# A four-layer graph network on one core: tables cleared in a later block, features split in four steps, edge twins compared by shift, node networks on pairs of tiles, a hidden layer activated in halves

## The chip, the core and the metric

The kernel runs on one core of one Trainium2 chip. The time is the device time of one execution, in microseconds (us). TensorE (PE in the rows) multiplies, and its weight loads are shown apart as PEld; VectorE is DVE, ScalarE is ACT, GpSimd is POOL, and SyncE (SP) issues most DMAs. Engines run side by side and meet at semaphores.

## What is computed

12,500 nodes with 32 features, 400,000 edges sorted by target, four layers that share one pattern:

```
x = x + L0(relu(layernorm(x)))     # edge networks both ways, summed per node, then a node network
x = x + L1(relu(layernorm(x)))     # segment_sum(h[src] * weight, dst)
x = x + L2(relu(layernorm(x)))     # (1 + eps) * h + segment_sum(h[src], dst)
x = x + L3(relu(layernorm(x)))     # two graph convolutions: h @ W1, then @ W2, each a segment sum, normed by degree
L0: flow = relu(relu([x_dst, x_src, edge_attr] @ W1 + b1) @ W2 + b2), forward and backward weights
    out  = relu(relu([fwd_agg, bwd_agg] @ W1n + b1n) @ W2n + b2n)
```

## The kernel before

The names of the parts, with the lines of the profile:

**First block (L206 to L262).** VectorE makes constants. ScalarE's queue fetches the first target of each of 625 chunks of 640 edges (L244), writes them to memory (L249) and reads them back on all partitions (L251), and VectorE turns them to f32 as `base` (L235). SyncE writes zeros from the tile `zero` (L213) to seven tables of 1.6 MB (L259), to the tails of five feature tables (L261) and to one more (L262), and waits until all have landed. A block ends when all engines are done, and only then does the next begin.

**Second block (L297 to L400).** SyncE loads the edge lists `src_i` and `dst_i` and the features `xb` (L300 to L304), then biases and weights. VectorE waits for the loads, takes the layer norm (L169 to L179, result `hb`), waits until ScalarE's queue has stored `hb` (L335), splits it into three bf16 parts `hp` with `split_parts` (L189: cast, subtract, cast, subtract, cast; the remainder is kept in place), and computes where each edge goes. There each edge of a group of `CHUNK` = 5 is compared with each earlier one of the group (L378 to L382): ten pairs, two instructions each, over 625 elements that lie five places apart.

**Edge stage (L565 to L1190).** 49 spans of 25 units. A unit is 4 tiles of 128 edge cells (the last unit of a span has 2). Per unit TensorE runs, in this order written out by hand in `period`: `first_layer` (L1093, into `p_hidden`), `gather` of the next unit (L1086), in 13 of 25 units the counting and near look-up of one chunk (L1035, L1042, L1058), `second_layer` (L1099 puts the bias into `p_flow`, L1102 multiplies `hidden` tile by tile), `look_up` two units ahead (L1074), and `add_up` of the unit before (L1120, L1124, L1125). ScalarE's order per unit is `activate` (L906, `hidden` from `p_hidden` with a bias, one instruction for 512 columns), `copy_tall` (L912), in chunk units `taken` (L925) and `raw` (L935), then `copy_flow` (L944, L945), `rec` (L918) and the counts (L953). VectorE adds up (L832, L833, L836), splits the flow (L816, L819, L822), builds one-hot tiles (L782, L791, L801) and, in alternate units, works on chunks (L730, L738 or L746, L749, L752); once per span it computes indices (L765, L772, L773). The semaphore `a_hidden` counts the activations and `second_layer` waits for it once, ahead of its first tile. Before its first chunk VectorE also clears `total` (L877), 128 x 9506 f32, and GpSimd's scatters (L705) wait for VectorE's `to_row`.

**Rest.** A block that sums up; `node_mlp` (L1499) for L0's node network, which is called again for L3's; `weighted_sum` for L1; `counted_sum` three times (L2, and both sums of L3). The two kinds of sum begin with `split_parts`; in `counted_sum` for 14 blocks of nodes first, then for the other 84, and TensorE waits for each (L2062).

`node_mlp` goes over 25 turns of 4 tiles of 125 nodes, in a loop of 5 turns. A turn is: VectorE copies columns (L1534), TensorE transposes four tiles (L1564), VectorE copies features (L1538), TensorE multiplies by w1 (L1570), ScalarE activates (L1553), TensorE multiplies each tile by w2 (L1577), VectorE takes the result (L1542). The three steps of TensorE are staggered over neighbouring turns.

## Time and profile before

| | us |
|---|---|
| median of 3 runs | 9328.88 (9318.22 to 9331.82) |
| the profiled execution | 9329.05 |
| its span, first to last instruction | 9327.2 |
| TensorE busy | 8379.2 (90%), 93277 instructions |
| VectorE busy | 6418.3 (69%) |
| ScalarE busy | 4634.2 (50%) |
| GpSimd busy | 3251.4 (35%) |

The busy shares are averages over stages of different kinds, so each stage is read by itself: a view by windows gives what each engine does in a stretch and TensorE's granted clock (1.00 is 2.4 GHz, 0.50 is 1.2 GHz). In a timeline row the columns are start, duration, engine, line, operation and shapes, and in brackets how long the engine was idle before and what released it. Matmul rows overlap each other: the distance between two starts says more than a duration.

### The profile page before, as it was taken

Reading aid. Unit: us, or ns where it says so; the run is one execution under the profiler, and the core shown is the slowest. Engines: PE = TensorE matmul, PEld = TensorE weight load, DVE = VectorE, ACT = ScalarE, POOL = GpSimd, SP = SyncE. Lnnn points to the kernel's source line nnn. Section 1 sums busy time; section 2 is a strip of 40 time slices with the busy share of each in tenths; the row PEclk is TensorE's granted clock in tenths of the full one; section 3 lists DMA queues with packets and bytes.
Section 4 is the critical chain, followed back from the end, with each engine's and each line's share of the span. In section 5 each row is a group of like instructions: output and inputs, shape, how many; then the busy total and the mean of one; then the engine's idle time right before and its main releaser. Section 6 shows DMA issues by size and latency. Waiting matters only on the chain. (4 is left out here: it accounts for less than half of the span.)

```text
span 9327.2 us, 292454 instructions
## 1 busy us (share of the span) xinstructions
PE 8379.2 (90%) x93277; PEld 7029.9 (75%) x93277; DVE 6418.3 (69%) x15976; ACT 4634.2 (50%) x11254; POOL 3251.4 (35%) x3133
## 2 busy tenths in 40 slices
PE   0999999999999999999999995699996995997897
PEld 0777777777777777777777772588885995995797
DVE  5898999898998989999989982889887002001101
ACT  0677777777777777777777770344442000000000
POOL 0666666566666656666666620000000000000000
PEclk9999999999999999999999995799998997996898
DMA  5676666666676666666666731444443885883786
GB/s 142 178 188 180 186 180 190 181 181 178 180 188 180 185 176 193 180 184 179 192 179 184 189 105 30 125 134 141 136 136 110 295 294 190 294 294 104 235 294 230
DMA packets 1216785, 1707.27 MB, mean 183 GB/s; under 512 B 397357, under 2 KB 931869, under 8 KB 1212702
## 3 DMA queue, kind: packets, MB, share of 16 engines
q1 hardware_dynamic: 959896, 1472.75, 53.4%
q10 hardware_dynamic: 155458, 135.01, 5.5%
q0 software_dynamic: 100000, 81.80, 3.0%
q8 instruction: 731, 11.98, 0.5%
q14 instruction: 700, 5.73, 0.2%
HBM read 1272.19 MB, written 416.81 MB: 181 GB/s over the span
## 5 line engine op out<-in xcount | busy, mean ns | idle before, releaser
L705 POOL DMA_INDIRECT records<-raw,to_row x3125 | 3250.5, 1040 | 2170.6 <-DVE to_row L752 1313.8
L1102 PE MATMUL p_flow<-w,hidden 128*128 128x64 f32 x9604 | 1348.6, 284 | 73.1 <-ACT hidden L906 17.4
L953 ACT ACTIVATE counted<-p_count 128x512 fp8e4<-128x512 f32 x2401 | 1366.5, 616 | 21.1 <-PE p_count L1120 12.7
L1102 PEld LDWEIGHTS p_flow<-w,hidden 128*128 128x128 f32 x9604 | 1179.6, 193 | 254.6 <-ACT hidden L906 166.9
L1125 PE MATMUL p_fwd<-parts 128*96 128x272 bf16 x4802 | 1338.0, 280 | 0.0
L1120 PE MATMUL p_count<-parts,from_hot 128*128 128x256 bf16 x4802 | 1313.7, 274 | 7.0 <-DVE parts L822 4.0
L1093 PE MATMUL p_hidden<-tall,w_stack 80*128 80x512 f32 (+1 forms) x2450 | 1254.2, 593 | 36.2 <-issue 36.2
L1086 PEld LDWEIGHTS p_tall<-identity,rec 128*80 128x80 f32 x4802 | 554.0, 119 | 672.0 <-issue 664.9
L1124 PE MATMUL p_bwd<-parts,from_hot 128*128 128x113 bf16 x4802 | 1032.5, 215 | 0.0
L906 ACT ACTIVATE hidden<-p_hidden,b 128x512 f32<-128x512 f32 x1225 | 831.5, 679 | 375.0 <-PE p_hidden L1093 359.4
L832 DVE TENSOR_TENSOR total<-p_bwd,total 128x388 f32<-128x388 f32 x1225 | 677.4, 553 | 310.2 <-PE p_fwd L1125 222.9
L801 DVE TENSOR_TENSOR parts<-offset_b,info 128x1088 bf16<-128x1088 bf16 x1225 | 867.9, 709 | 0.0
L1764 DVE TENSOR_TENSOR l_to_hot<-offset_b,l_info 128x3808 bf16<-128x3808 bf16 x343 | 731.7, 2133 | 67.6 <-PE l_p_sum L1880 67.5
L1086 PE MATMUL p_tall<-identity,rec 128*80 128x128 f32 x4802 | 735.8, 275 | 0.5 <-issue 0.5
L912 ACT ACTIVATE tall<-p_tall 80x512 f32<-80x512 f32 x1225 | 702.6, 574 | 4.6 <-PE p_tall L1086 4.1
L1880 PE MATMUL l_p_sum<-l_to_hot,l_parts 128*96 128x272 bf16 x4802 | 697.5, 287 | 0.0
L2041 PE MATMUL l3a_p_wide<-l3a_piece,l3a_parts 128*97 128x272 fp8e4 x4802 | 568.9, 281 | 95.0 <-DVE l3a_parts L196 95.0
L1125 PEld LDWEIGHTS p_fwd<-parts 128*96 128x96 bf16 x4802 | 600.4, 125 | 59.6
L2041 PE MATMUL l_p_wide<-l_piece,l_parts 128*97 128x272 fp8e4 x4802 | 569.2, 281 | 83.3 <-DVE l_parts L196 83.3
L944 ACT ACTIVATE parts<-p_flow 128x256 bf16<-128x256 f32 x1225 | 461.2, 377 | 365.8 <-PE p_flow L1102 362.9
L2041 PEld LDWEIGHTS l3a_p_wide<-l3a_piece,l3a_parts 128*97 128x97 bf16 x4802 | 556.1, 126 | 96.1 <-issue 95.5
L2041 PEld LDWEIGHTS l_p_wide<-l_piece,l_parts 128*97 128x97 bf16 x4802 | 556.2, 126 | 84.6 <-issue 83.8
(226 smaller groups left out, 14679.7 us busy)
## 6 DMA issues: line engine op xcount, KB each, us to landing
dst_row<-in_dst SPq DMA_DIRECT2D x625, 320.0 KB
l_piece<-counts SPq DMA_DIRECT2D x343, 476.0 KB
l3a_piece<-counts SPq DMA_DIRECT2D x343, 476.0 KB, 4.4
l3b_piece<-counts SPq DMA_DIRECT2D x343, 476.0 KB, 4.4
counts<-counted SPq DMA_DIRECT2D x1176, 136.0 KB
l_src_row<-src_rows SPq DMA_DIRECT2D x343, 448.0 KB, 4.5
src_row<-src_rows SPq DMA_DIRECT2D x1176, 128.0 KB
rec<-records SPq DMA_DIRECT2D x49, 2550.0 KB
```

The lines of the kernel that those rows point to most:

```text
L705: nc.gpsimd.indirect_dma_start(out=records[z.k], out_offset=bass.IndirectOffsetOnAxis(ap=to_row[z.k][:, m, t:t + 1], axis=0), in_=raw[r][: ...
L801: nc.vector.tensor_tensor(parts[q][:, 0:cells_in(u), 0:WINDOW].rearrange("p b (n w) -> p b n w", w=2), offset_b[:, :].rearrange("p (n w) - ...
L906: nc.scalar.activation(hidden[q][:, 0:width], p_hidden[:, 0:width], ACT.Relu, bias=b1[:, 0:1]).then_inc(a_hidden, 1)
L953: nc.scalar.activation(counted[r][:, 2 * n:2 * n + 2, 0:MAIN], p_count[n][:, :].rearrange("p (b w) -> p b w", b=2), ACT.Copy, saturate=Tru ...
L1086: last = nc.tensor.transpose(p_tall[0:FEED, i * P:(i + 1) * P], rec[z.k][:, i, u * REC:u * REC + FEED], identity[:, :])
L1093: nc.tensor.matmul(p_hidden[:, 0:width], w_stack[:, :], tall[q][:, 0:width], start=True, stop=True).then_inc(s_hidden, 1)
L1102: last = nc.tensor.matmul(p_flow[:, i * 2 * D:(i + 1) * 2 * D], hidden[q][:, i * P:(i + 1) * P], w2[:, :], start=False, stop=i == cells_in ...
L1120: counting = nc.tensor.matmul(p_count[i // 2][:, (i % 2) * MAIN:(i % 2 + 1) * MAIN], from_hot[q][:, i, :], parts[q][:, i, 0:MAIN], start=T ...
L1124: nc.tensor.matmul(p_bwd[:, i * TAILED:(i + 1) * TAILED], from_hot[q][:, i, :], parts[q][:, i, tailed], start=True, stop=True)
L1125: last = nc.tensor.matmul(p_fwd[0:ALL, 0:WINDOW], parts[q][:, i, forward], parts[q][:, i, 0:WINDOW], start=u == 0 and i == 0, stop=u == UN ...
L1764: nc.vector.tensor_tensor(to_hot[(k + u) % 2][:, :, :].rearrange("p b (n w) -> p b n w", w=2), offset_b[:, :].rearrange("p (n w) -> p n w" ...
L2041: last = nc.tensor.matmul(p_wide[k][0:SPLIT, 0:WINDOW], parts[:, q * PIECE + b, :], piece[q][:, b, :], start=q == 0 and b == 0, stop=q == ...
```

## The change

Six edits:

1. The zero writes leave the first block. `zero` is set in the second block, and SyncE issues the writes behind the loads and ahead of the weights; the wait for them stands at the block's end, and on ScalarE's queue ahead of the store of `hb`.
2. `split_parts` takes the remainder's place as an argument and has four steps: the lowest part is written by the second subtraction. In the second block the remainder goes to `xc0`, so `hb` stays whole and the wait for its store goes.
3. Twins are compared by shift: for shift 1 to 4, all edges of a group that have one so many places ahead of them, in two instructions each.
4. `total` is cleared by GpSimd ahead of its first scatter.
5. `activate` works in halves of a unit, two instructions of 256 columns, and `second_layer` waits ahead of each half.
6. `node_mlp` puts two tiles side by side: weights of twice the rows and columns with zeros off the diagonal, two transposes, one product with 250 columns and two second products a turn. Six weight loads in place of three, behind a wait for two clears.

```diff
-        def split_parts(step, parts, feat, blocks):
-            for n in range(PARTS):
-                part = parts[:, blocks, n * D:(n + 1) * D]
-                step(nc.vector.tensor_copy(part, feat[:, blocks, :]))
-                if n < PARTS - 1:
-                    step(nc.vector.tensor_tensor(feat[:, blocks, :], feat[:, blocks, :], part, ALU.subtract))
+        def split_parts(step, parts, feat, blocks, rest):
+            high, mid, low = (parts[:, blocks, n * D:(n + 1) * D] for n in range(PARTS))
+            step(nc.vector.tensor_copy(high, feat[:, blocks, :]))
+            step(nc.vector.tensor_tensor(rest[:, blocks, :], feat[:, blocks, :], high, ALU.subtract))
+            step(nc.vector.tensor_copy(mid, rest[:, blocks, :]))
+            step(nc.vector.tensor_tensor(low, rest[:, blocks, :], mid, ALU.subtract))
...
                         sp.dma_start(xb[0:REST, FULL_BLOCKS, :], a["x"][FULL_BLOCKS * P:n_nodes]).then_inc(loaded, DMA)
...
+                        sp.wait_ge(z_ready, 1)
+                        tables = [(t, D) for t in (fwd_sum, fwd_general, bwd_general)] + list(zip(sums, widths))
+                        for table, w in tables:
+                            sp.dma_start(table.rearrange("(p r) c -> p (r c)", p=P), zero[:, 0:FILL * w]).then_inc(filled, DMA)
...
                         sp.wait_ge(stored, 2 * DMA)
+                        sp.wait_ge(filled, DMA * (len(tables) + len(feats) + 1))
...
                         act.wait_ge(ready, 2)
+                        act.wait_ge(filled, DMA * (len(widths) + 3 + len(feats) + 1))
                         act.dma_start(feats[4].rearrange("(b p) f -> p b f", p=P), hb[:, :, :]).then_inc(stored, DMA)
-                        act.wait_ge(stored, DMA)
...
-                        dve.wait_ge(stored, DMA)
...
-                        split_parts(step, hp, hb, slice(0, BLOCKS))
+                        split_parts(step, hp, hb, slice(0, BLOCKS), scratch0[2])
...
-                        for t in range(1, CHUNK):
-                            for e in range(t):
-                                twin = same_bin[e % 2][:, :]
-                                step(nc.vector.tensor_tensor(twin, in_chunks[:, :, t], in_chunks[:, :, e], ALU.is_equal))
-                                step(nc.vector.scalar_tensor_tensor(out=spots[:, :, t], in0=twin, scalar=float(SLOTS), in1=spots[:, :, t], op0=ALU.mult, op1=ALU.add))
+                        for shift in range(1, CHUNK):
+                            twin = same_bin[:, 0:NC * (CHUNK - shift)].rearrange("p (n t) -> p n t", t=CHUNK - shift)
+                            step(nc.vector.tensor_tensor(twin, in_chunks[:, :, shift:CHUNK], in_chunks[:, :, 0:CHUNK - shift], ALU.is_equal))
...
+                    nc.gpsimd.memset(total[:, :], 0.0).then_inc(p_total, 1)
...
-                    nc.vector.memset(total[:, :], 0.0).then_inc(v_init, 1)
...
-                        nc.scalar.activation(hidden[q][:, 0:width], p_hidden[:, 0:width], ACT.Relu, bias=b1[:, 0:1]).then_inc(a_hidden, 1)
+                        for at in halves(u):
+                            nc.scalar.activation(hidden[q][:, at], p_hidden[:, at], ACT.Relu, bias=b1[:, 0:1]).then_inc(a_hidden, 1)
...
-                        reach(pe, a_hidden, j + 1)
                         for i in range(cells_in(u)):
+                            if i % (cells_in(u) // 2) == 0:
+                                reach(pe, a_hidden, j * 2 + (i // (cells_in(u) // 2) + 1))
```

How the order moves at three places. First TensorE in a unit of the edge stage, from the near look-up to the next unit's look-up, before and now:

```order
L1058 MATMUL p_flow<-near,near_hot 128x32 x4
L1099 MATMUL p_flow<-b,ones 128x256 [waits act_flow]
L1102 MATMUL p_flow<-w,hidden 128x64 [waits act_hidden]
L1102 MATMUL p_flow<-w,hidden 128x64 x3
L1074 MATMUL p_tall<-hp,src_hot 128x32 [waits act_tall,dve_hot]
```

```order
L1060 MATMUL p_flow<-near,near_hot 128x32 x4
L1101 MATMUL p_flow<-b,ones 128x256 [waits act_flow]
L1105 MATMUL p_flow<-w,hidden 128x64 [waits act_hidden]
L1105 MATMUL p_flow<-w,hidden 128x64
L1105 MATMUL p_flow<-w,hidden 128x64 [waits act_hidden]
L1105 MATMUL p_flow<-w,hidden 128x64
L1076 MATMUL p_tall<-hp,src_hot 128x32 [waits act_tall,dve_hot]
```

The third tile has a wait of its own; nothing else moved.

Second, VectorE in the second block, from the norm's last step to the first step after the split (`n0_stored` is the store of `hb`):

```order
L179 TENSOR_SCALAR hb<-xc 128x3136 [waits n0_v]
L196 CAST hp<-hb 128x98x32 [waits n0_v,n0_stored]
L198 TENSOR_TENSOR hb<-hb,hp 128x3136 [waits n0_v]
L196 CAST hp<-hb 128x98x32 [waits n0_v]
L198 TENSOR_TENSOR hb<-hb,hp 128x3136 [waits n0_v]
L196 CAST hp<-hb 128x98x32 [waits n0_v]
L360 CAST span_at<-span_i 128x49 [waits n0_v,n0_made]
```

```order
L179 TENSOR_SCALAR hb<-xc 128x3136 [waits n0_v]
L195 CAST hp<-hb 128x98x32 [waits n0_v]
L196 TENSOR_TENSOR xc<-hb,hp 128x3136 [waits n0_v]
L197 CAST hp<-xc 128x98x32 [waits n0_v]
L198 TENSOR_TENSOR hp<-xc,hp 128x98x32 [waits n0_v]
L356 CAST span_at<-span_i 128x49 [waits n0_v,n0_made]
```

One step and the wait for the store are gone.

Third, TensorE in the loop of the first node network:

```order
L1564 MATMUL p_t_mlp<-identity,cols_mlp 64x125 x4
L1561 REGISTER_ALU
L1564 MATMUL p_t_mlp<-identity,cols_mlp 64x125 x4
L1570 MATMUL p_h_mlp<-feat_mlp,w_mlp 64x500
L1561 REGISTER_ALU
L1564 MATMUL p_t_mlp<-identity,cols_mlp 64x125 x4
L1570 MATMUL p_h_mlp<-feat_mlp,w_mlp 64x500
L1577 MATMUL p_o_mlp<-w_mlp,hid_mlp 125x32 x4
```

```order
L1573 MATMUL p_t_mlp<-identity,cols_mlp 128x125 x2
L1570 REGISTER_ALU
L1573 MATMUL p_t_mlp<-identity,cols_mlp 128x125 x2
L1580 MATMUL p_h_mlp<-feat_mlp,w_mlp 128x250
L1570 REGISTER_ALU
L1573 MATMUL p_t_mlp<-identity,cols_mlp 128x125 x2
L1580 MATMUL p_h_mlp<-feat_mlp,w_mlp 128x250
L1587 MATMUL p_o_mlp<-w_mlp,hid_mlp 125x64 x2
```

The steps and their stagger are the same, with half the instructions or half the columns in each.

## Rows read from the trace of the kernel before

**Rows 1.** By windows: us, busy of PE, PEld, DVE, ACT, POOL, clock, DMA

```profile
0.00:35.40 35.40, 0.00 (x0) 0.00 (x0) 6.69 (x20) 0.02 (x2) 0.64 (x6) 1.00 0.82 337
...
220.00:5604.00 5384.00, 5249.72 (x56650) 4128.55 (x56647) 4898.58 (x14378) 3963.31 (x9963) 3245.51 (x3120) 0.98 0.66 179
...
5691.00:5829.00 138.00, 115.69 (x350) 64.69 (x350) 27.94 (x75) 16.80 (x25) 0.00 (x0) 0.50 0.00 0
```

**Rows 2.** Waits: who waited for whom; us in total, times, longest

```profile
PEld p_flow L1102 <- ACT hidden L906: 166.9, 498, 0.5
...
PE p_flow L1102 <- ACT hidden L906: 17.4, 50, 0.4
```

**Rows 3.** Timeline of TensorE, a unit without a chunk, then one with

```profile
3019.49 0.28 PE L1099 MATMUL p_flow<-b,ones 3*128 3x256 bf16 x1
3019.89 1.11 PE L1102 MATMUL p_flow<-w,hidden 128*128 128x64 f32 x8
...
3024.20 0.28 PE L1099 MATMUL p_flow<-b,ones 3*128 3x256 bf16 x1
3024.41 1.10 PE L1102 MATMUL p_flow<-w,hidden 128*128 128x64 f32 x8
```

**Rows 4.** Timeline of ScalarE in the same unit, and in a short unit

```profile
3019.16 0.69 ACT L906 ACTIVATE hidden<-p_hidden,b 128x512 f32<-128x512 f32 x1 [0.26 <-PE p_hidden L1093]
...
3021.04 0.38 ACT L944 ACTIVATE parts<-p_flow 128x256 bf16<-128x256 f32 x1 [0.71 <-PE p_flow L1102]
...
5597.75 0.47 ACT L906 ACTIVATE hidden<-p_hidden,b 128x256 f32<-128x256 f32 x1
```

**Rows 5.** Timeline of VectorE: starts of two units, the second behind the indices

```profile
3022.54 0.56 DVE L832 TENSOR_TENSOR total<-p_bwd,total 128x388 f32<-128x388 f32 x1 [0.23 <-PE p_fwd L1125]
...
3074.83 0.56 DVE L832 TENSOR_TENSOR total<-p_bwd,total 128x388 f32<-128x388 f32 x1
```

**Rows 6.** Timeline of the first and second block

```profile
20.34 0.49 DVE L235 CAST base<-base_i 128x625 f32<-128x625 int32 x1 [11.92 <-DMA base_i<-chunk_bases]
35.39 0.36 SPq L300 DMA_DIRECT2D src_i<-in_src_tiles  x1
...
57.38 0.44 SPq L318 DMA_DIRECT2D b_rows<-b_p  x1
...
58.83 1.18 SPq L321 DMA_DIRECT2D b<-b_rows  x4
```

**Rows 7.** Timeline of VectorE in the second block

```profile
85.86 1.79 DVE L196 CAST hp<-hb 128x3136 bf16<-128x3136 f32 x1 [10.82 <-DMA feats<-hb]
...
117.40 3.41 DVE L375 TENSOR_TENSOR spot<-spot,span_at 128x3120 f32<-128x3120 f32 x1
120.84 1.28 DVE L381 TENSOR_TENSOR same_bin<-bins 128x625 bf16<-128x625 bf16 x1
```

**Rows 8.** Timeline of the edge stage's start

```profile
172.33 7.98 DVE L877 MEMSET total<- 128x9506 f32 x1 [1.95 <-issue]
...
183.76 0.56 DVE L738 TENSOR_SCALAR near_hot<-dst_row,compare 128x640 bf16<-128x640 int32 x1 [1.01 <-DMA dst_row<-in_dst]
...
186.50 1.12 POOL L705 DMA_INDIRECT records<-raw,to_row  x1 [150.75 <-DVE to_row L752]
```

**Rows 9.** Timeline of one step of the first node network's loop

```profile
5704.15 1.01 PE L1564 MATMUL p_t_mlp<-identity,cols_mlp 125*64 125x125 f32 x4 [0.79 <-DVE cols_mlp L1534]
5705.10 1.93 PE L1570 MATMUL p_h_mlp<-feat_mlp,w_mlp 64*64 64x500 f32 x2
5706.95 1.88 PE L1577 MATMUL p_o_mlp<-w_mlp,hid_mlp 64*125 64x32 f32 x8
...
5709.40 0.66 DVE L1538 COPY feat_mlp<-p_t_mlp 64x500 f32<-64x500 f32 x1
...
5709.63 1.01 PE L1564 MATMUL p_t_mlp<-identity,cols_mlp 125*64 125x125 f32 x4 [0.79 <-DVE cols_mlp L1534]
```

**Rows 10.** Timeline of TensorE, second wait at the start of a counted sum

```profile
7219.02 13.81 PE L2041 MATMUL l_p_wide<-l_piece,l_parts 128*97 128x272 fp8e4 x98 [7.40 <-DVE l_parts L196]
```

More of the change, by code:

```diff
@@ L252, in _ @@
                     act.wait_ge(spanned, 2 * DMA)
-                @block.sync
-                def _(sp):
-                    sp.wait_ge(z_ready, 1)
-                    tables = [(t, D) for t in (fwd_sum, fwd_general, bwd_general)] + list(zip(sums, widths))
-                    for t, w in tables:
-                        sp.dma_start(t.rearrange("(p r) c -> p (r c)", p=P), zero[:, 0:FILL * w]).then_inc(filled, DMA)
-                    for t in feats:
-                        sp.dma_start(t[n_nodes:BLOCKS * P], zero[0:BLOCKS * P - n_nodes, 0:D]).then_inc(filled, DMA)
-                    sp.dma_start(near_rows[BLOCKS * P:ROWS].rearrange("(p r) c -> p (r c)", p=P), zero.ap().bitcast(BF16)[:, 0:(FILL - BLOCKS) * ALL]).then_inc(filled, DMA)
-                    sp.wait_ge(filled, DMA * (len(tables) + len(feats) + 1))
         with ExitStack() as c:
@@ L1575, in second_product @@
                                 pe.sem_inc(s_turn, 1)
-                                for q in range(QUAD):
-                                    last = nc.tensor.matmul(p_o[u % 2][:, q * D:(q + 1) * D], hid[u % 2][:, q * LANES:(q + 1) * LANES], w2_s[:, :],
+                                for q in range(PAIRS):
+                                    last = nc.tensor.matmul(p_o[u % 2][:, q * 2 * D:(q + 1) * 2 * D], hid[u % 2][:, q * LANES:(q + 1) * LANES], w2_s[:, :],
                                                             start=True, stop=True)
```

82 lines of the change are left out of this document (49 added, 33 removed).

## The prediction, as it was made before the changed kernel ran

> **What bounds the kernel now.** I read the view by windows first, because the stages differ [rows 1]. Until 35.4 us no engine computes much: VectorE is busy for 6.69 us, while DMA is at 0.82. In the edge stage (220 to 5604 us, 58% of the time) TensorE is busy for 5249.72 of 5384 us at a clock of 0.98, and VectorE for 4898.58 (91%), so TensorE bounds it with VectorE close behind. The first node network takes 138 us at a clock of 0.50, with TensorE busy for 115.69.
>
> Then I read what TensorE still waits for in the edge stage. The waits name one partner: the weights of the second layer wait for ScalarE's `hidden` 498 + 50 = 548 times [rows 2]. What such a wait costs is the distance between the starts of the bias matmul and of the second layer [rows 3]: 0.40 us where no chunk lies between, 0.21 us where one does. So 0.19 to 0.20 us are lost in 548 units, some 11 of 25 in each of the 49 spans.
>
> Outside that stage everything is a chain: VectorE waits 11.92 us for `base_i`, the second block begins at 35.39 us though VectorE was done at 20.83 [rows 6], and it waits 10.82 us for a store [rows 7].
>
> **First block: -23 us.** Without the zero writes it ends with `base`, now cast at 20.34 us [rows 6]. Its chain is fetch, small write, wide read. The fetch was over at about 5.5 us, before the writes had begun to matter. A small write with a free queue takes 58.83 - 57.38 = 1.45 us [rows 6], so the wide read can begin at 7.0. It is 312 KB; taking 4.5 us (a 448 KB load of the weighted sum, by the page's list of DMA issues), it lands at 11.5, the cast ends at 12.0, and 0.6 us later the second block begins, at 12.6 where it was 35.4. Ends: if the read lands as late as before, the block begins at 21.4 (-14); if it takes 3 us, at 11.1 (-24). I take -23, since nothing is left that it could queue behind.
>
> **Second block: -23 us.** Its loads are issued ahead of the zero writes on the same queue, so I let VectorE's norm begin as long after the block's start as before. VectorE sets `zero` while it waits for the loads. The writes took some 30 us in the first block; here they run beside the norm, the split and all that follows, over 90 us of VectorE. What is queued behind them (weights, `near_rows`, the store of `hb`) has no reader before the block's end. That cover is why I cost the moved writes at nothing; if loads and writes shared the DMA engines evenly, the loads would be late by up to the time of a table or two, some 4 to 8 us (30 / 7 is 4.3 a table). The wait of 10.82 us goes, and one cast of 1.79 us [rows 7]. Nothing else is late: the split reads `hb`, which is there.
>
> Twins: twenty steps of 1.28 + 0.03 us are 26.1 us. A step has 625 elements, 2.0 ns each, where L375 does 3120 in 3.41 us, 1.09 ns each [rows 7]. The shifts handle 2500, 1875, 1250 and 625 elements in the same ten times 625. If only the last stays at 2.0 ns, the cost is 2 x (5625 x 1.09 + 1.28) + eight gaps = 15.1 us: -11. Ends: every element at 2.0 ns saves only gaps, -1; every one at 1.09 gives -12. I take -10.5, as long runs are what L375 has. The Trainium skill, page "SBUF — State Buffer", section "Door 1: The DMA port swizzle", says that accesses that cross to a new 16-byte line each time pay a penalty; twins 20 bytes apart do, and runs of two or more do less. By that rule the sum is the same 15 us, by the pessimist's reading of the row alone 25 us.
>
> Sum of the second block: -10.8 - 1.8 - 10.5 = -23.
>
> **`total` on GpSimd: 0.** VectorE's first chunk waits for `dst_row` anyway until 183.76 us, and the first scatter starts at 186.50; GpSimd, idle since the block before, can begin the clear by 172.33 at the latest, when VectorE did [rows 8]. It hides if it takes less than 14 us; VectorE's took 7.98 us. No row shows a large clear on GpSimd; its small `iota` rows grow by 0.8 ns an element, which would make 8 us. At twice or three times that, 0 to +8. Nor is there a gain, since the landing of `dst_row` stays.
>
> **Hidden layer in halves: -78 us.** The 512-column activation takes 0.69 us, one of 256 columns 0.47 [rows 4], so the first half is ready 0.21 us sooner, just what is lost [rows 3]. The second is ready by 0.94 us at the latest; TensorE wants it two tiles (half of 1.1 us) after the first, at about 0.52 + 0.45 = 0.97. So 548 x 0.20 = 110 us are on offer. ScalarE pays up to 2 x 0.47 - 0.69 = 0.25 us a unit, queued ahead of `tall`, which the next look-up waits for; ScalarE sits idle for 0.71 us before L944 in this unit [rows 4], which carries it.
>
> VectorE is what comes next. Before L832, the first step of its unit, a typical idle time is 0.23 us; but behind the indices, once a span, it starts without any [rows 5], and so it does over the last units of a span. TensorE takes 0.20 us less there and is then held by VectorE. I give up 3 of 11 units in each span: 49 x 8 x 0.20 = 78 us. Ends: all of it, -110; half the units lost, -50. The new wait within the layer costs me nothing: `add_up` has such a wait ahead of its third tile and TensorE goes on there without a break.
>
> **Node networks: -97 us.** A step of the loop lasts 5709.63 - 5704.15 = 5.48 us [rows 9]: transposes 0.95, first product 1.85, second product and the way back over VectorE 2.68, of which 0.79 is idle. Four transposes at 0.21 become two, but their weights have twice the columns, which I charge with 0.1: -0.3. The first product has half the columns: 1.85 is 2 x 0.83 and overhead, so -0.8; less 0.1 for its wider weights. The second has four instructions fewer of 0.21: -0.84. Together -1.85 to -2.0 a turn, and the features' copy (0.66 us, half the columns, perhaps 0.40) stands twice in five turns on the path, another -0.1: about -2.04 a turn, -51 for 25 turns, -102 for both networks. Each pays for three more weight loads of 0.6 us each and the clears ahead of them: +2.5, twice. Sum -97; ends -80 (nothing from the copy, wider weights shown twice) and -115.
>
> **Splits in the sums: -8 us.** TensorE waits for the second split of a counted sum [rows 10], which loses a cast of 84 blocks (1.56 us) and one of 14 blocks (0.40): -2.0, three times; the weighted sum loses 1.8.
>
> **Sum.** -23 - 23 - 78 - 97 - 8 = -229. The profiled execution took 9329.05 us, 0.17 over the median of 9328.88, so both give **9100 us**, 2.5% less.
>
> **Rivals.**
> - *VectorE takes ScalarE's place in the edge stage* (or the second half is late): TensorE gains 0 to 0.05 us a unit. For it: VectorE at 91%, and units without any slack [rows 5]. Against: 0.23 us of idle in the others. 9100 + 65 = 9165, between 9150 and 9178.
> - *The node networks warm up.* TensorE is busy for 115.69 of 138 us there and has a clock of 0.50 [rows 1], so being busy was not enough; with 128 rows and columns in use it could be. Of the new turn of 3.4 us TensorE holds about 2.5; at 2.4 GHz half of that goes: 50 x 1.25 = 62 us, 9038. The Trainium skill, page "TensorE: Matmul & The Clock Gate", section "What's actually happening", has the clock throttled by default and released by activity; by that rule the network would have run at the higher clock already, and the row disagrees.
> - *The new wait breaks TensorE's flow (slower).* Its place is ahead of the third tile of the second layer, in all 1225 units; the value waited for comes out of register arithmetic. The bias matmul, which has such a wait, starts 0.2 us late after the transposes. At 0.2 us a unit it costs 245 us and takes away the 78: 9100 + 78 + 245 = 9423. It decides from (229 - 78) / 1225 = 0.12 us a unit. Against: the break-free waits in `add_up`.
> - *The zero writes delay the loads or a reader:* +8 to +20, inside the range.
>
> **How the numbers follow.** Forecast 0.66, VectorE as bound 0.19, warm networks 0.09, broken flow 0.04, all else 0.02. The forecast's own ends add up to 9060 to 9150. To hold 8 in 10 the range goes from 9045 to 9165: it leaves out the warm networks, the flow and half of the VectorE case. A measurement of this kernel tells 0.2% (19 us) from no change; broken flow ends slower, and the rest faster: faster 0.94, same 0.02, slower 0.04.
>
> **What would show it.** Right: the second block begins near 12.6 us; VectorE's first cast of the split follows the norm at once; eight twin steps sum to 15 us; L1105 starts 0.21 us after L1101 in all units; VectorE's idle before its first step of a unit shrinks to about 0.1; a network takes some 87 us at 0.50. Wrong: a gap inside L1105, `tall` waited for by L1076, GpSimd's first scatter late, a network at 1.00 or no shorter than 100 us.

## The result, and the profile after

The changed kernel takes 9019.83 us (median of 3 runs, 9007.98 to 9037.5) where the kernel before takes 9328.88: ratio 0.9674, 95% interval 0.9652 to 0.9696, so 309 us or 3.3% less. The forecast was 9100 us, 229 less. The profiled execution took 9037.5 us (span 9035.7), the slowest of the three, so the profiles differ by 291.5 us of span. I cut both spans at the first and last instruction of each stage on TensorE:

| stretch | before, us | after, us | difference | forecast |
|---|---|---|---|---|
| start to the edge stage's first second layer | 220.3 | 176.8 | -43.5 | -46 |
| edge stage | 5377.5 | 5364.3 | -13.2 | -78 |
| the two node networks, and the load ahead of each | 133.5 + 131.7 + 97.1 + 35.4 | 74.1 + 83.6 + 100.2 + 36.6 | -103.2 | -97 |
| weighted sum | 1228.0 | 1106.9 | -121.1 | 0 |
| the splits ahead of the sums and in them | | | -8.9 | -8 |
| all else | | | -1.6 | 0 |

Two lines are far off, on opposite sides: the edge stage gave 13 us instead of 78, and the weighted sum, in which the change touches only the split ahead of its loop, gave 121 us that I had no term for. The 13 us are the low end: TensorE's edge stage with the same executed instructions took 5338 to 5378 us in the six profiled executions of the changed kernel and its padded copies (middle 5347, so some 30 us less than before), and 5376 to 5378 us in the three of the kernel before.

By windows, the changed kernel's edge stage, first network, weighted sum and second network (columns as in [rows 1]):

```profile
176.80:5541.00 5364.20, 5266.46 (x56621) 4154.32 (x56619) 4899.77 (x14363) 4166.77 (x11180) 3229.74 (x3120) 0.98 0.67 180
5641.20:5715.30 74.10, 56.58 (x200) 46.52 (x200) 20.58 (x72) 11.75 (x25) 0.00 (x0) 0.52 0.00 0
...
5787.90:6894.80 1106.90, 1104.58 (x20213) 991.50 (x20209) 1103.08 (x1075) 573.46 (x1077) 0.00 (x0) 1.00 0.45 147
...
8274.40:8358.00 83.60, 67.18 (x200) 40.09 (x200) 19.25 (x72) 11.76 (x25) 0.00 (x0) 0.50 0.00 0
```

The weighted sum before, in the same view:

```profile
5901.00:7132.00 1231.00, 1137.84 (x20284) 1020.89 (x20285) 1106.81 (x1076) 572.79 (x1078) 0.00 (x0) 0.95 0.43 135
```

TensorE was busy for 1138 of 1231 us at a clock of 0.95, and is now busy without a break at 1.00. The timeline of TensorE before shows a gap like this one 22 times, once for each jump back of the stage's loop, 3.5 to 4.5 us each and 90 us in all. Behind a gap the matmuls are longer for a while (L1869 takes 0.53 us instead of 0.35), and the granted clock reads 0.50 there (6027 to 6030 us) and 1.00 ahead of the gap (6018 to 6021 us):

```profile
6021.93 0.97 PE L1880 MATMUL l_p_sum<-l_to_hot,l_parts 128*96 128x272 bf16 x7
6026.56 1.28 PE L1861 MATMUL l_p_got<-l_hp,l_src_hot 128*128 128x32 bf16 x42 [3.66 <-DVE l_src_hot L1758]
6027.69 0.53 PE L1869 MATMUL l_p_got<-l_parts,l_minus 128*128 128x448 bf16 x1
```

The profile blames VectorE, but the list of DMA queues has another difference. Packets, MB and share of queue 8 (`instruction`, the program's own code) over this stage before:

```profile
q8 instruction: 215, 3.52, 1.2%
```

and after:

```profile
q8 instruction: 16, 0.26, 0.1%
```

A packet is 16 KB (3.52 MB / 215). Before, the code came anew in each iteration, nine or ten packets a time; after, only in the first, and 6 more behind the loop. That became the first thing to test.

The edge stage. Groups of the changed kernel's page (busy, mean ns of one, idle time before, what ended it); the waits of [rows 2] have nearly gone:

```profile
L1105 PE MATMUL p_flow<-w,hidden 128*128 128x64 f32 x9604 | 1348.3, 283 | 8.1 <-ACT hidden L908 0.3
...
L1105 PEld LDWEIGHTS p_flow<-w,hidden 128*128 128x128 f32 x9604 | 1179.3, 193 | 158.6 <-ACT hidden L908 19.5
...
L908 ACT ACTIVATE hidden<-p_hidden,b 128x256 f32<-128x256 f32 (+1 forms) x2450 | 1018.5, 467 | 393.8 <-PE p_hidden L1095 377.3
```

Where had the gain gone? I summed the distances between starts over 1191 units, from the timeline. From the bias matmul to the second layer: 352.7 us before, 258.1 after, 95 less, nearly the 110 that were on offer. From the look-up (L1076) to `add_up` (L1123): 372.1 before, 426.6 after, 54.5 more. (Some 15 more are lost among the count and `near` matmuls.) A unit without a chunk before:

```profile
3019.74 0.58 ACT L912 ACTIVATE tall<-p_tall 80x512 f32<-80x512 f32 x1
...
3020.84 0.46 PE L1074 MATMUL p_tall<-hp,src_hot 128*128 128x32 bf16 x12
...
3021.14 0.27 PE L1120 MATMUL p_count<-parts,from_hot 128*128 128x256 bf16 x1
```

and after:

```profile
2968.04 0.28 PE L1101 MATMUL p_flow<-b,ones 3*128 3x256 bf16 x1
...
2968.25 1.10 PE L1105 MATMUL p_flow<-w,hidden 128*128 128x64 f32 x8
2968.44 0.59 ACT L914 ACTIVATE tall<-p_tall 80x512 f32<-80x512 f32 x1
...
2969.19 0.46 PE L1076 MATMUL p_tall<-hp,src_hot 128*128 128x32 bf16 x12
...
2969.71 0.28 PE L1123 MATMUL p_count<-parts,from_hot 128*128 128x256 bf16 x1
```

The second layer starts at once (0.21 us). But `tall` ended 0.52 us ahead of the look-up before and 0.16 us ahead of it now. The look-up itself isn't late (0.95 us behind the second layer's start before, 0.94 now); what follows it is: `add_up` starts 0.52 us behind it instead of 0.30. Between them the program has five waits and two register sums. My reading: TensorE's sequencer stands at the look-up's wait until `tall` is there, and has too little lead left to get through the waits behind it in time. All units of the changed kernel, ordered by that lead, agree: where `tall` ended 0.1 to 0.2 us ahead of the look-up (405 units) `add_up` started 0.38 us behind the look-up on average, where it ended 0.7 to 0.8 us ahead (484 units) 0.30 us. Before, `tall` was at least 0.5 us ahead in all units but one.

The prologue, timeline of the changed kernel; the answers to [rows 6 to 8]:

```profile
9.80 0.49 DVE L233 CAST base<-base_i 128x625 f32<-128x625 int32 x1 [4.78 <-DMA base_i<-chunk_bases]
...
10.79 0.42 SPq L289 DMA_DIRECT2D src_i<-in_src_tiles  x1
...
33.38 3.42 DVE L169 TENSOR_REDUCE mean<-xb 128x98 f32<-128x3136 f32 x1
...
54.27 1.79 DVE L195 CAST hp<-hb 128x3136 bf16<-128x3136 f32 x1
...
87.41 2.76 DVE L376 TENSOR_TENSOR same_bin<-bins 128x2500 bf16<-128x2500 bf16 x1
...
101.80 1.28 DVE L377 SCALAR_TENSOR_TENSOR spot<-same_bin,spot 128x625 f32<-128x625 bf16 x1
...
126.36 8.02 POOL L715 MEMSET total<- 128x9506 f32 x1 [115.23 <-POOLq L286]
...
139.90 0.55 DVE L740 TENSOR_SCALAR near_hot<-dst_row,compare 128x640 bf16<-128x640 int32 x1 [10.95 <-DMA dst_row<-in_dst]
...
142.64 1.13 POOL L706 DMA_INDIRECT records<-raw,to_row  x1 [8.25 <-DVE to_row L754]
```

The second block begins at 10.79 us (before 35.39), the split follows the norm without a wait, the eight twin steps take 15.4 us, and the clear of `total` on GpSimd, 8.02 us, ends at 134.38 us, 8.25 us before the first scatter starts. The norm does start later behind the block's start, 22.59 us instead of 18.90. Of these 3.7 us, 3.5 lie in the issue of the last large load:

```profile
37.36 14.20 SPq L304 DMA_DIRECT2D xb<-in_x  x1
```

in the kernel before, and in the changed one, with the first zero write behind it:

```profile
12.81 17.74 SPq L293 DMA_DIRECT2D xb<-in_x  x1
...
31.18 0.38 SPq L299 DMA_DIRECT2D fwd_sum<-zero  x1
```

So the delay was there before the first zero write was issued, and the writes didn't make it. What did is open.

One turn of each node network's loop (the first network from 5646.44, the second from 8314.03):

```profile
5646.44 0.65 PE L1573 MATMUL p_t_mlp<-identity,cols_mlp 125*128 125x125 f32 x2 [0.79 <-DVE cols_mlp L1543]
5646.88 1.05 PE L1580 MATMUL p_h_mlp<-feat_mlp,w_mlp 128*128 128x250 f32 x2
5647.73 0.94 PE L1587 MATMUL p_o_mlp<-w_mlp,hid_mlp 128*125 128x64 f32 x4
...
5649.46 0.65 PE L1573 MATMUL p_t_mlp<-identity,cols_mlp 125*128 125x125 f32 x2 [0.79 <-DVE cols_mlp L1543]
...
8314.03 0.60 PE L1573 MATMUL p_t_mlp<-identity,cols_mlp 125*64 125x125 f32 x2 [0.69 <-DVE cols_mlp L1543]
8314.55 1.20 PE L1580 MATMUL p_h_mlp<-feat_mlp,w_mlp 64*128 64x250 f32 x2
8315.68 1.10 PE L1587 MATMUL p_o_mlp<-w_mlp,hid_mlp 128*125 128x64 f32 x4
...
8317.47 0.60 PE L1573 MATMUL p_t_mlp<-identity,cols_mlp 125*64 125x125 f32 x2 [0.69 <-DVE cols_mlp L1543]
```

A turn is 3.02 us in the first and 3.44 in the second, where it was 5.48 [rows 9] and 5.38. The clock reads 0.50 in the second network, the lower level throughout, and 0.52 in the first, which had one stretch at the higher level near its end (two turns of 2.52 and 2.16 us instead of 2.98 and 3.02). And the second wait of a counted sum, the answer to [rows 10]:

```profile
6980.76 13.91 PE L2051 MATMUL l_p_wide<-l_piece,l_parts 128*97 128x272 fp8e4 x98 [5.81 <-DVE l_parts L198]
```

### The profile page after: what moved, and what is told of

It reads as the page before. It is cut to its first block and busy times, and to the rows that moved or that the text cites. A ratio compares the mean times of both kernels' runs of the same rounds, so it can differ in the third digit from the quotient of the medians.

```text
span 9035.7 us, 295269 instructions
## 1 busy us (share of the span) xinstructions
PE 8259.5 (91%) x92977; PEld 6989.5 (77%) x92977; DVE 6380.7 (71%) x15959; ACT 4832.2 (53%) x12479; POOL 3243.7 (36%) x3134
## 5 line engine op out<-in xcount | busy, mean ns | idle before, releaser
L1105 PE MATMUL p_flow<-w,hidden 128*128 128x64 f32 x9604 | 1348.3, 283 | 8.1 <-ACT hidden L908 0.3
L1123 PE MATMUL p_count<-parts,from_hot 128*128 128x256 bf16 x4802 | 1318.0, 274 | 23.7 <-issue 7.9
L1105 PEld LDWEIGHTS p_flow<-w,hidden 128*128 128x128 f32 x9604 | 1179.3, 193 | 158.6 <-ACT hidden L908 19.5
L908 ACT ACTIVATE hidden<-p_hidden,b 128x256 f32<-128x256 f32 (+1 forms) x2450 | 1018.5, 467 | 393.8 <-PE p_hidden L1095 377.3
L1890 PE MATMUL l_p_sum<-l_to_hot,l_parts 128*96 128x272 bf16 x4802 | 668.7, 279 | 0.0
L2051 PE MATMUL l3b_p_wide<-l3b_piece,l3b_parts 128*97 128x272 fp8e4 x4802 | 568.3, 280 | 41.3 <-DVE l3b_parts L198 41.3
```

The lines of the kernel that those rows point to most:

```text
L908: nc.scalar.activation(hidden[q][:, at], p_hidden[:, at], ACT.Relu, bias=b1[:, 0:1]).then_inc(a_hidden, 1)
L1105: last = nc.tensor.matmul(p_flow[:, i * 2 * D:(i + 1) * 2 * D], hidden[q][:, i * P:(i + 1) * P], w2[:, :], start=False, stop=i == cells_in ...
L1123: counting = nc.tensor.matmul(p_count[i // 2][:, (i % 2) * MAIN:(i % 2 + 1) * MAIN], from_hot[q][:, i, :], parts[q][:, i, 0:MAIN], start=T ...
L2051: last = nc.tensor.matmul(p_wide[k][0:SPLIT, 0:WINDOW], parts[:, q * PIECE + b, :], piece[q][:, b, :], start=q == 0 and b == 0, stop=q == ...
```

## The experiments

The kernel before ran again beside each group: medians 9327.8 (first group), 9322.5 (second), 9346.9 (third), 9313.8 (single run, fourth). Each summary gives the stage on which it turns; stages are cut as above. The weighted sum is taken from the first to the last of its summing matmuls here: 1223 us before, 1102 after.

**First group: where the code lies, the halves undone, fewer waits.** The padding stands in the edge stage's general path, which the data never take:

```diff
-                    both_paths(pe, all_fit, lambda: pe.sem_inc(g_turn, 1), general)
+                    def padded():
+                        for _ in range(64):
+                            pe.sem_inc(g_turn, 1)
+                        general()
+                    both_paths(pe, all_fit, lambda: pe.sem_inc(g_turn, 1), padded)
```

*after_pad64.* 

> The changed kernel with 64 more instructions on TensorE, in a branch of the program that is never taken and that stands ahead of the weighted sum. They are not executed; they only move the code behind them by 64 x 64 bytes = 4 KB. In the program's code the weighted sum's loop on TensorE is 1719 instructions, 110,016 bytes; with the 64 added it lies across eight pieces of 16 KB (the size of the instruction queue's packets in the trace), in the changed kernel across seven, in the kernel before across eight. Theory (the weighted sum gained 121 us because its loop is no longer fetched anew in every iteration): the stage takes 1228 us again instead of 1107, instruction packets in it rise from 16 to about 215, TensorE has 22 gaps of about 4 us at the loop's end, and the whole takes 9020 + 121 = 9141 us. Rival (the gain came from the new split, or from where data lie): nothing moves, 9020 us.

Measured: 9019.36 us, 16 packets, weighted sum 1102 us. Nothing moved: my theory's own expectation missed.

*before_pad112* (the same in the kernel before, 112 instructions). 

> The kernel before with 112 more instructions on TensorE, in the same branch that is never taken: 7 KB, after which the weighted sum's loop lies across seven pieces of 16 KB. Nothing that is executed changes. Theory (code placement): the weighted sum falls from 1228 to 1107 us, its instruction packets from 215 to about 16, the whole from 9329 to 9208 us. Rival (the gain belongs to an edit of the change): 9329 us.

Measured: 9358.15 us, ratio 1.0032 (1.0020 to 1.0045); 214 packets. This missed as well, but not as the rival would have it: the weighted sum took 1255 us instead of 1223, with two gaps an iteration instead of one, for instructions that nobody executes. So place does matter, and my map of places was wrong.

*after_one_hidden* undoes the halves:

```diff
-                        for at in halves(u):
-                            nc.scalar.activation(hidden[q][:, at], p_hidden[:, at], ACT.Relu, bias=b1[:, 0:1]).then_inc(a_hidden, 1)
+                        width = cells_in(u) * P
+                        nc.scalar.activation(hidden[q][:, 0:width], p_hidden[:, 0:width], ACT.Relu, bias=b1[:, 0:1]).then_inc(a_hidden, 1)
...
+                        reach(pe, a_hidden, j + 1)
                         for i in range(cells_in(u)):
-                            if i % (cells_in(u) // 2) == 0:
-                                reach(pe, a_hidden, j * 2 + (i // (cells_in(u) // 2) + 1))
```

> The changed kernel with the hidden layer whole again (one activation of 512 columns, one wait), all else as changed. Theory (the halves take 96 us off the wait for the hidden layer and give back 83 us elsewhere in the unit): the edge stage goes from 5364 to 5377 us. Without the halves' 200 and more instructions TensorE's code moves, and the weighted sum's loop lies across eight pieces again: 1107 to 1228 us. Together 9020 + 13 + 121 = 9154 us. Rival, as I had forecast: the halves are worth 78 us in the edge stage and nothing outside it, 9098 us.

Measured: 9043.81 us, ratio 0.9699 (0.9683 to 0.9715) against 0.9673 for the change. The halves are worth 24 us, in line with the edge stage's 13 to some 30 and far from my 78. The weighted sum stayed at 1102 us, so that half of the expectation missed with the same wrong map.

*after_fewer_waits:*

```diff
                         reach(pe, v_split, j + 1)
-                        reach(pe, v_from, j + 1)
-                        reach(pe, v_to, j + 1)
-                        reach(pe, v_total, j * 3)
```

Of the waits for VectorE, `v_split` stays and comes last: VectorE finishes what the three others wait for ahead of the split's third step, in its own order. So no matmul can have been held for what the three wait for, only by the time that it takes TensorE to go through them.

> The changed kernel without three of the waits ahead of TensorE's add_up (for VectorE's from_hot, to_hot and total of the same or an earlier unit); VectorE finishes all three, in its own order, before the third step of the split, for which TensorE still waits. 64 instructions in the branch that is never taken keep the weighted sum's loop in seven pieces. Theory (since the halves, `tall` is ready only as the look-up begins, so TensorE's sequencer reaches the waits and register sums behind the look-up too late): the distance from the look-up's start to add_up's start, 0.30 us before and up to 0.5 us now, goes back to 0.30 in most units, 54 us less in the edge stage at most and 25 at least, 8966 to 8995 us. Rival (VectorE's split or ScalarE's evictions end last there): 9020 us.

Measured: 9119.06 us, ratio 0.9775 (0.9759 to 0.9792), and inside it two opposite things: the edge stage fell to 5282.9 us (from 5364, or from the 5346 that the same stage took in after_pad64), and the weighted sum rose to 1263 us with 213 packets. The place again.

**Second group: the map corrected.** With starts counted from the beginning of TensorE's code, modulo 16 KB, the loop had been fetched once at 2816, 6400 and 6912, and always at 1088, 2240 and 10304. I now put it at 4800 each time.

*before_pad170.* 

> The kernel before with 170 instructions in TensorE's branch that is never taken. The five runs so far fit a code placement whose 16 KB pieces begin 2.2 to 2.8 KB later than I counted them: the weighted sum's loop was fetched once (15 or 16 packets) where it starts 2816, 6400 or 6912 bytes into my pieces, and in every iteration (213 or 214) at 1088, 2240 and 10304. With 170 it starts at 4800, in the middle of the good stretch. Theory (placement alone, corrected for that offset): 16 packets in the stage, 1102 us instead of 1223, the whole 9328 - 121 = 9207 us. Rival (the kernel before has something else that makes its loop fetch): 9328 us or more, 214 packets.

Measured: 9209.23 us, ratio 0.9874 (0.9858 to 0.9891). The kernel before, with not one executed instruction changed, is 113 us faster. Its weighted sum by windows, then the instruction queue over the same stretch:

```profile
5908.00:7012.00 1104.00, 1102.65 (x20178) 990.31 (x20174) 1099.44 (x1071) 570.66 (x1075) 0.00 (x0) 1.00 0.46 146
```

```profile
q8 instruction: 16, 0.26, 0.1%
```

Busy without a break at 1.00, as in the changed kernel. So the weighted sum's gain (1223 to 1103 us here) comes from place alone, and no edit of the change makes them as such.

*fewer_waits_pad104.* 

> The changed kernel without the three waits ahead of add_up, again, with 104 instead of 64 instructions in the branch never taken, so that the weighted sum's loop starts at 4800 too. Theory (placement): the edge stage stays at 5283 us, the weighted sum takes 1102 instead of 1263 us with 16 packets, the whole 9119 - 160 = 8959 us, which beats both kernels. Rival (the slower weighted sum has to do with the waits that were left out): 9119 us.

Measured: 8962.21 us, ratio 0.9616 (0.9600 to 0.9632), faster than both kernels. The edge stage:

```profile
176.20:5463.50 5287.30, 5211.62 (x56622) 4123.22 (x56619) 4875.28 (x14363) 4134.00 (x11180) 3264.47 (x3120) 0.99 0.67 183
```

From look-up to `add_up` the 1191 units now sum to 379.1 us (426.6 in the changed kernel, 372.1 before), and 992 of them have the distance of 0.28 to 0.32 us (591, 1019). VectorE's and ScalarE's work is the same. So the loss lay in the waits that TensorE's sequencer goes through: the 407 units with `tall` 0.1 to 0.2 us ahead now average 0.31 us, as the 548 units with the smallest lead did before.

*fewer_waits_one_hidden* (both edits above). 

> The same without the three waits, and with the hidden layer whole again (weighted sum's loop at 4800). It tells what the halves are worth where TensorE's sequencer has less to do behind the look-up. Theory (the halves give back their gain because the sequencer comes late behind the look-up, which only the halves make it): leaving the three waits out gives next to nothing without the halves, 5370 us falls to 5360 to 5365 in the edge stage and the whole is 9034 to 9039 us, so that the halves are now worth 75 to 80 us against fewer_waits_pad104. Rival (three waits fewer shorten every unit, with halves or without): 5370 - 63 = 5307 us, the whole 8981 us, and the halves stay worth 24 us.

Measured: 9034.6 us, ratio 0.9694 (0.9678 to 0.9710). Without the halves the three waits are worth 9 us; with them 57. That is what the reading by `tall`'s lead asks for: with one activation the lead is 0.5 us or more, and the waits cost little. And with the waits out, the halves are worth 9034.6 - 8962.2 = 72 us, near the 78 I had forecast for them.

*fewer_waits_loop16:*

```diff
-LOOP = 4
+LOOP = 16
```

> As fewer_waits_pad104, but with 16 spans instead of 4 in an iteration of the edge stage's loop on every engine: the loop jumps back once instead of ten times (143 instructions in the branch never taken keep the weighted sum's loop at 4800). Each span that ends an iteration took 6 to 8 us more than the others, and the one behind it 2 to 3 us more. Theory (the jump back costs TensorE a wait for its code and then some time at the lower clock): nine jumps fewer by 8 to 10 us each, 72 to 90 us, 8959 - 80 = 8879 us. Rival (the cost comes from something that the spans do every fourth time, or straight code has to be fetched at the same price): 8959 us.

Measured: 8884.0 us, ratio 0.9531 (0.9515 to 0.9546), 78 us less. The edge stage:

```profile
176.60:5385.30 5208.70, 5162.92 (x56623) 4089.71 (x56619) 4880.03 (x14363) 4129.28 (x11180) 3239.74 (x3120) 1.00 0.68 185
```

What a jump back costs is to be seen in the changed kernel's timeline of TensorE, at the end of an iteration:

```profile
1178.63 0.28 PE L1128 MATMUL p_fwd<-parts 128*96 128x272 bf16 x1
1181.56 1.12 PE L1095 MATMUL p_hidden<-tall,w_stack 80*128 80x512 f32 x2 [2.65 <-issue]
...
1185.37 0.24 PE L1060 MATMUL p_flow<-near,near_hot 126*128 126x32 bf16 x3 [1.36 <-issue]
...
1185.86 1.97 PE L1105 MATMUL p_flow<-w,hidden 128*128 128x64 f32 x8
```

TensorE waits 2.65 us for nothing that the profile shows, 1.36 again a little later, and then the second layer takes 1.97 us instead of 1.10, at a granted clock of 0.50 from 1183 us on. The code comes anew all the time here, jump or not (506 instruction packets in the stage of fewer_waits_pad104, 481 with 16 spans), so fetching in straight code costs nothing that these runs show, and the jump does. `LOOP` holds for every engine: the run takes the jumps of all engines out together and doesn't price TensorE's alone.

**Third group.** *after_pad76* (12 instructions more than after_pad64). 

> The changed kernel with 76 instead of 64 instructions in TensorE's branch that is never taken: the weighted sum's loop starts at 7680 in my count instead of 6912. Seven runs bound the good stretch: loops at 2816, 4800, 6400 and 6912 were fetched once, at 1088, 2240 and 10304 in every iteration; a stretch of 16384 x 7 - 110016 = 4672 bytes that holds 2816 and 6912 and not 2240 ends between 6912 and 7488. Theory (placement in 16 KB pieces): at 7680 it is fetched in every iteration, 214 packets, 1102 us become 1223 to 1263, the whole is 9019 + 121 to 161 = 9140 to 9180 us, for twelve instructions that nobody executes. Rival (another rule than pieces of 16 KB, that has let 64 pass): 9019 us.

Measured: 9064.06 us, ratio 0.9702 (0.9678 to 0.9725), 16 packets, weighted sum 1101 us: the expectation missed; the good stretch is longer than seven pieces of 16 KB would make it. The whole is slower than after_pad64 by an amount within what the runs of this group scatter (9044.66 to 9082.96), and lies in the edge stage, 5378 us.

*fewer_waits_one_wait:*

```diff
+                        reach(pe, a_hidden, j * 2 + 2)
                         for i in range(cells_in(u)):
-                            if i % (cells_in(u) // 2) == 0:
-                                reach(pe, a_hidden, j * 2 + (i // (cells_in(u) // 2) + 1))
```

> As fewer_waits_pad104, with two activations for the hidden layer but TensorE waiting for both ahead of the first tile (loop of the weighted sum at 4800). It prices ScalarE's second activation alone. Two of 256 columns end 0.84 us after the first began, one of 512 columns 0.69 us. Theory (by the trace's durations): in some 550 units the second layer starts 0.15 us later than with the single activation, so the whole is 550 x 0.15 = 83 us over fewer_waits_one_hidden (9035), 9118 us; the early start of the halves then is worth 83 + 73 = 156 us. Rival (other work of the unit hides the later start): 9035 us.

Measured: 9168.67 us, ratio 0.9813 (0.9797 to 0.9830). From the bias matmul to the second layer the units sum to 435.5 us against 352.1 in fewer_waits_one_hidden, 83 more, exactly the term. But the stage is 5471.4 us against 5358.7, 113 more: some 30 us come on top elsewhere. They are spread: 11 us between `add_up` and the next first layer, 12 among the count and `near` matmuls, the rest in smaller steps. Why is open, and so the whole missed its 9118 us.

*loop24_full_rows* has `LOOP = 24` and, for the second network,

```diff
-                w1_s = sb(f"w1_{tag}", [2 * k, 2 * H], c=c)
+                w1_s = sb(f"w1_{tag}", [P, 2 * H], c=c)
-                feat = [sb(f"feat_{tag}{q}", [2 * k, PAIRS * LANES], c=c) for q in range(2)]
+                feat = [sb(f"feat_{tag}{q}", [P, PAIRS * LANES], c=c) for q in range(2)]
...
+                        if 2 * k < P:
+                            for q in range(2):
+                                nc.vector.memset(feat[q][:, :], 0.0).then_inc(s_zero, 1)
+                            dve.wait_ge(s_zero, 4)
```

> As fewer_waits_loop16, with 24 spans in an iteration, so that the edge stage's loop never jumps back, and with the second node network's first product over 128 rows, 64 of them zeros, instead of 64 (loop of the weighted sum at 4800). Theory for the loop: 8 to 10 us less in the edge stage, 5209 to 5200 us. Theory for the rows: with 128 rows a first product starts the second product 0.85 us later, in the first network, with 64 rows 1.13 us later, in the second; over 128 rows the second network is 25 x 0.28 = 7 us shorter, 83.6 to 77 us, less 1 us for the zeros. The whole 8884 - 9 - 6 = 8869 us. Rivals: the first network is faster for another reason (its copies or its operands), 83.6 us stays; or straight code of that length stalls, and the edge stage stays at 5209 us.

Measured: 8851.76 us beside 9346.9 for the kernel before: ratio 0.9478 (0.9461 to 0.9494), 5.2% less and the fastest of all. The edge stage is 5182.2 us (26 less than with 16 spans; 9 expected, but equal code differed by up to 40 us between profiled executions), the second network 69.6 us instead of 83.6 (14 less; 7 expected). One of its early turns, at a clock of 0.50:

```profile
8115.59 0.60 PE L1578 MATMUL p_t_mlp<-identity,cols_mlp 125*64 125x125 f32 x2 [0.70 <-DVE cols_mlp L1548]
8115.98 1.10 PE L1585 MATMUL p_h_mlp<-feat_mlp,w_mlp 128*128 128x250 f32 x2
8116.87 0.94 PE L1592 MATMUL p_o_mlp<-w_mlp,hid_mlp 128*125 128x64 f32 x4
8118.51 0.60 PE L1578 MATMUL p_t_mlp<-identity,cols_mlp 125*64 125x125 f32 x2 [0.70 <-DVE cols_mlp L1548]
```

2.92 us a turn. From start to start the transposes gave 0.13 us, the first product 0.24 and the second, whose own form didn't change, 0.15 (its four matmuls fell from 1.10 to 0.94 us). That makes 10 of the 14 us. The other 4 come from the clock, which went to the higher level for a stretch in each of the last three of the five iterations; there two turns took some 2.45 and 2.06 us. Two windows:

```profile
8102.00:8116.00 14.00, 10.61 (x40) 8.29 (x38) 3.92 (x15) 2.35 (x5) 0.00 (x0) 0.50 0.00 1
...
8144.00:8158.00 14.00, 10.63 (x43) 8.24 (x43) 3.91 (x15) 2.35 (x5) 0.00 (x0) 0.63 0.00 0
```

The expectation had neither the shorter neighbours nor the clock.

**Fourth group: where the good places end** (one run each).

*after_pad86.* 

> The changed kernel with 86 instructions in TensorE's branch that is never taken: the weighted sum's loop starts at 8320. So far fetched once: 2816, 4800, 6400, 6912, 7680; in every iteration: 10304, 1088, 2240. Theory A (the loop stays if it and the start of the piece behind it fit, so that the good stretch is longer than the 4672 bytes of seven pieces by some 2 to 3 KB): the last good start lies between 7680 and 10304, and of this run and the two beside it (8960, 9600) those below it have 16 packets and 1102 us, those above 214 and 1223 us or more. Theory B (the earlier good runs were good for another reason than their place): no order along the start.

*after_pad96.* 

> The same with 96 instructions, start at 8960. Theory A: 16 packets if the last good start lies above 8960, else 214; in no case 214 here and 16 at 9600. Theory B: no order.

*after_pad106.* 

> The same with 106 instructions, start at 9600. Theory A: 214 packets and 9140 us or more if the last good start lies below 9600. Theory B: no order.

Measured: 9017.19, 9035.23 and 9046.17 us. All the places together:

| start of the loop, modulo 16 KB | packets in the stage | weighted sum, us | kernels |
|---|---|---|---|
| 1088, 2240 | 214, 213 | 1255, 1263 | before_pad112, after_fewer_waits |
| 2816, 4800, 6400, 6912, 7680, 8320 | 15 or 16 | 1101 to 1103 | the change, and ten more |
| 8960, 9600 | 52 | 1124, 1126 | after_pad96, after_pad106 |
| 10304 | 214 | 1223 | before |

Place orders the runs, as theory A says, but its packets for 8960 and 9600 (16 or 214) missed: there is a middle state. In both runs four of the 22 jumps back fetched nine packets, with a gap of 4.0 to 4.8 us each, and the other eighteen fetched none, for 22 to 24 us in all; which four differs between the two. So at the edge of the good stretch the place alone doesn't decide, and what does is open. The good stretch is at least 8320 - 2816 = 5504 and at most 8960 - 2240 = 6720 bytes long, of 16,384. What rule makes it that long isn't settled.

## Why the prediction was right or wrong

**What bounds the kernel: a stage left out.** The views by windows and waits were read for the edge stage, the prologue and the networks. The weighted sum was read only for its split. Its clock of 0.95 and its 90 us of gaps stood in the trace of before and had no term in the sum. The step that failed is the sum itself, which took a stage as untouched because the diff edits nothing in its loop; the runs show 113 us (before_pad170) to 121 us (the two profiles) from a shift of its code. No edit aims at it: the halves add waits and register sums to TensorE's code and the networks take matmuls out, and the loop came to lie at 2816 instead of 10304. With 5.5 to 6.7 thousand of 16,384 bytes good, 34 to 41 places in a hundred are: that the change gained these 121 us is luck. Without them it would have come to some 9141 us. The misses of the two stages run against each other, so the 80 us between forecast and result hide a larger error. The forecast's own ends, added as they stand, give 9047 to 9163 us, not 9060 to 9150; the stated range is near the former.

**Hidden layer in halves, -78: wrong.** The working was right up to 0.20 us in some 550 units: L1105 starts 0.21 us behind L1101, and the wait within the layer costs nothing. What failed is the sentence that ScalarE's idle 0.71 us carries the longer activation. That idle time lies behind `tall`. `tall` itself comes later, and TensorE's sequencer needs it ahead of the look-up; the page showed no such wait since TensorE still had matmuls queued. The halves gave 95 us and lost 54.5 behind the look-up, 15 and more at the count matmuls; 24 us remain by after_one_hidden. With the three waits out the halves give 72, near my 78, but not for my reason: the step from bias to second layer gave 96, and the 24 lost are spread over several steps of a unit, with none traced to VectorE.

**The rival that VectorE takes ScalarE's place** named this size (0 to 0.05 us a unit) but not the cause. In the changed kernel the split ended 0.4 us or more ahead of `add_up` in 950 of 1224 units, and it is a likely bound only in the add-ups of units 0, 17, 18, 22 and 23 of a span (0.23 to 0.33 us ahead); fewer_waits_pad104 freed the rest with VectorE's work unchanged.

**The rival that the wait breaks TensorE's flow** is near the truth with its place wrong: eight matmuls of L1105 still take 1.10 us. It is the waits two groups further on that run late.

**First block, -23: right.** It ended 24.6 us sooner. The wide read was issued at 6.28 us and its cast began at 9.80, 3.5 us later, where I had taken 7.0 and 4.5 from a larger load.

**Second block, -23: right but for its start, 4 us too much.** The twins took 15.4 us plus gaps where 15.1 was forecast, and the wait and the cast went. But the norm began 22.6 us after the block's start, before 18.9. These 3.7 us have the size of the rival of 4 to 8 us that I had put at nothing, but not its cause: the last load's issue was already 3.5 us longer when the first zero write went out at 31.18 us. The step that failed is to let the norm begin as long after the block's start as before; why it didn't is open. Together 19.3 us.

**`total` on GpSimd, 0: right.** 8.02 us (forecast 8), hidden behind `dst_row`.

**Node networks, -97: right sum, unequal parts.** -59.4 and -48.1 for the loops, and +4.3 for the loads ahead of them (+5 forecast). A turn lost 2.46 us in the first (5.48 to 3.02) and 1.94 in the second (5.38 to 3.44), where I had 2.04 for both: I charged the wider weights a loss that the full 128 rows more than repay, as loop24_full_rows bears out for the second network. The rival of warm networks came true only in part: one stretch at the higher level in the first network (0.52), none in the second (0.50), three stretches in the second network of loop24_full_rows (0.57 over the network).

**Splits in the sums, -8: right.** -6.9 in the three counted sums, -2.0 ahead of the weighted sum.

## What to carry to other kernels

Read every stage's gaps and clock, also of stages that a change doesn't touch, and the instruction queue's packets beside them: a long TensorE loop can be fetched once or in every iteration by where it lies, and a change moves it. When an edit makes one engine's step longer, look for the next result in that engine's order and for the consumer's lead over it, not for idle time further on; and leave out waits that a later result of the same engine already implies, since each one takes from that lead.

## What the runs showed of the hardware that I had not expected

- A TensorE loop of 1719 instructions (110,016 bytes by the program's code) is fetched once for 23 iterations, at 1102 us, or in each iteration, at 1223 to 1263 us, by its place modulo 16 KB; at 8960 and 9600 four of the 22 jumps back fetch it (1124 and 1126 us). The Trainium skill, page "Runtime: NRT & Kernel Launch", section "Instruction fetch mechanics", gives TensorE 128 KiB for its instructions, filled in blocks of 16 KiB. The traces agree with the block (3.52 MB in 215 packets). The same section says that a taken branch whose target isn't held has to wait for a fetch; the 22 gaps of 3.5 to 4.5 us in the kernel before agree. It also says that prefetch is purely sequential, without a cache's benefit; here the traces differ, and they decide: a loop of 110 KB that lies well is jumped back in 22 times without a gap or a packet.
- A jump back in the edge stage, whose code comes anew each time, costs 8 to 9 us: 78 us for nine of them on every engine (loop16), part of it a stretch at the lower clock level.
- Three waits fewer among a unit's some hundred instructions on TensorE gave 57 us where the result of ScalarE came 0.1 to 0.2 us ahead of its matmul in a third of the units (405 of 1222), and 9 us where it came 0.5 us ahead or more.
- At the lower clock (0.50), four second-product matmuls took 1.10 us in the network whose first product had 64 rows, and 0.94 us once that had 128, half of them zeros; the turn fell from 3.44 to 2.92 us. Why the rows of one matmul change the time of the next is open.
- Two activations of 256 columns in place of one of 512 put the end of the pair 0.15 us later, but cost the edge stage 113 us when nothing used the early half, where 550 x 0.15 is 83.
